# Reordering the first tiles of a two-stage conditional residual kernel: w0's table in two transfers, the slot wait later, filler matmuls on TensorE

## What was changed

w0 is stored in DRAM once for each of the four partition groups and comes in by two transfers to all 128 partitions, of half the slots each, instead of four to 32 partitions. On GpSimd the slots are waited for, and b_row_of computed, after the first two `add_identity`; the gather of tile 0's rows of B follows at once, that of tile 1 after the other two. The one-row bias matmuls of tile 1 move from ahead of `to_x2t(0)` to after the first half of tile 0, together with `to_x2t(1)`, and two filler matmuls into an unused part of PSUM stand behind `to_x2t(0)`. ScalarE converts x2t of tile 0 ahead of the second piece of w, and prepares tile 0's b_mid ahead of tile 1's A; VectorE makes b_t of tile 0 ahead of h. Transfers of x for tiles 2 to 5 are issued behind b0_all and no longer wait for GpSimd's gathers.

```diff
...
-        def s_rows(j):
-            return s_all[ROWS * j:ROWS * (j + 1), :, :].rearrange("p s d -> p (s d)")
+        def s_half(n):
+            return s_all[:, slots_of(n, 2), :].rearrange("p s d -> p (s d)")
...
             sp.dma_start(index[:], indices.rearrange("(a w) n -> a w n", a=1)).then_inc(index_in, 16)
-            for j in range(0, PER_TILE, 2):
-                sp.dma_start(s_rows(j), w0).then_inc(s_in, 16)
+            sp.dma_start(s_half(0), w0[:, 0:FEAT]).then_inc(s_in, 16)
             sp.dma_start(x_raw[0][:], x_tiles[0]).then_inc(x_in[0], 16)
...
                              lora_a[:, slots_of(n, PARTS), :]).then_inc(a_in[n], 16)
-            sp.dma_start(x_raw[2][:], x_tiles[2]).then_inc(x_in[2], 16)
             sp.dma_start(b0_all[:].rearrange("p s d -> p (s d)"),
                          biases[:, 0:SLOTS * ROWS].to_broadcast([P, SLOTS * ROWS])).then_inc(b0_in, 16)
-
-            sp.wait_ge(gathers_issued, 1)
-            for t in range(3, XS):
+            for t in range(2, XS):
                 sp.dma_start(x_raw[t][:], x_tiles[t]).then_inc(x_in[t], 16)
...
                     sp.wait_ge(x2t_made, t + 1)
+                    if t == 0:
+                        sp.wait_ge(fills_done, 1)
                     sp.dma_start(x_raw[t % XS][:], x_tiles[t + XS]).then_inc(x_in[t % XS], 16)
...
-            pool.wait_ge(slot_of_in, 16)
-            pool.wait_ge(rank_done, 1)
-            pool.tensor_scalar(b_row_of[:], slot_of[:], float(RANK), rank_f[:, 0:1], ALU.mult, ALU.add).then_inc(row_of_done, 1)
             pool.wait_ge(index_in, 16)
...
             add_identity(1)
+            pool.wait_ge(slot_of_in, 16)
+            pool.wait_ge(rank_done, 1)
+            pool.tensor_scalar(b_row_of[:], slot_of[:], float(RANK), rank_f[:, 0:1], ALU.mult, ALU.add).then_inc(row_of_done, 1)
+            pool.wait_ge(row_of_done, 1)
+            gather_b(0)
             add_identity(2)
             add_identity(3)
-            pool.wait_ge(row_of_done, 1)
-            gather_b(0)
             gather_b(1)
-            pool.memset(touched[:], 0.0).then_inc(gathers_issued, 1)
             lo_of_a(1)
...
             act.dma_start(bias_rows[:], biases).then_inc(rows_in, 16)
-            act.dma_start(s_rows(1), w0).then_inc(s_in, 16)
-            act.dma_start(s_rows(3), w0).then_inc(s_in, 16)
+            act.dma_start(s_half(1), w0[:, FEAT:]).then_inc(s_in, 16)
             act.dma_start(slot_of[:], slot_by_row).then_inc(slot_of_in, 16)
...
             hi_of_w(0)
+            first_hi_of_x2t(0)
             hi_of_w(1)
-            first_hi_of_x2t(0)
             hi_of_w(2)
...
             first_hi_of_x2t(1)
+            act.wait_ge(lo_rows_done, 1)
+            mid_of_b(0)
             for n in range(PARTS):
...
             hi_of_a(1)
-            act.wait_ge(lo_rows_done, 1)
-            mid_of_b(0)
...
             hi_of_ht(0)
-            hi_of_a(2)
+            mid_of_b(1)
             hi_of_x2t(2)
...
             place_w(3)
-            mid_of_b(1)
+            hi_of_a(2)
             for t in range(1, TILES):
...
             dve.wait_ge(eye_done, 1)
-            dve.wait_ge(s_in, 16 * PER_TILE)
+            dve.wait_ge(s_in, 16 * 2)
             place_first_w(0, of_first[0])
...
             lo_of_w(0)
+            first_lo_of_x2t(0)
             lo_of_w(1)
-            first_lo_of_x2t(0)
             lo_of_w(2)
...
             first_lo_of_a()
-            first_lo_of_x2t(1)
             dve.wait_ge(x2t_made, 1)
+            dve.wait_ge(fills_done, 1)
             place_first_w(2, of_first[2])
...
             dve.tensor_tensor(s_all[:], s_all[:], eye4[:].to_broadcast([P, SLOTS, ROWS]), ALU.add).then_inc(s_done, 1)
+            first_lo_of_x2t(1)
+            parts_of_b(0)
             dve.wait_ge(mask_done, 1)
...
             sum_x2t(2)
-            parts_of_b(0)
             parts_of_b(1)
...
             pe.wait_ge(ones_r_done, 1)
-            for t in range(2):
+            def first_to_x2t(t):
                 pe.wait_ge(b0_hi_done, t + 1)
...
                 part(x2t_ps[t][:], ones_r[:], first_b0[t][1][:].to_broadcast([1, CHUNKS, P]))
-            to_x2t(0)
+                to_x2t(t)
+
+            first_to_x2t(0)
+
+            for _ in range(FILL):
+                last = pe.matmul(out_ps[1][:, 1, 0:P], x_raw[0][:, 0:P], w_blk[0][:], start=True, stop=True)
+            last.then_inc(fills_done, 1)
...
             first_hi_by_hi()
-            to_x2t(1)
             first_lo_by_hi()
             first_hi_by_lo()
+            first_to_x2t(1)
             first_second_half()
...
-        'w0': given['L0_cond_weights'].transpose(1, 0, 2).reshape(ROWS, SLOTS * ROWS),
+        'w0': np.tile(given['L0_cond_weights'].transpose(1, 0, 2).reshape(ROWS, SLOTS * ROWS), (PER_TILE, 1)),
...
```

More of the change, by code:

```diff
@@ L17 @@
 W_PIECES = 4
+FILL = 2
 WROW = 2 * (HALF + HCOLS)
@@ L57, in build @@
         lane = sb("lane", [P, 1], i32)
-        touched = sb("touched", [P, 1])
         rank_i = sb("rank_i", [P, 1], i32)
@@ L117, in build @@
         b0_hi_done, b0_lo_done, a_first_in = sem("b0_hi_done"), sem("b0_lo_done"), sem("a_first_in")
-        gathers_issued = sem("gathers_issued")
         w_summed, w_hi_done, w_lo_done = sem("w_summed"), sem("w_hi_done"), sem("w_lo_done")
@@ L122, in build @@
         b_mid_done, b_done = sem("b_mid_done"), sem("b_done")
+        fills_done = sem("fills_done")
         x2t_made, x2t_summed, x2t_hi_done, x2t_lo_done = (sem(n) for n in (
```

## The computation

```python
# x (128, 32, 512); two index vectors of 128; 32 subjects, 32 slots, rank 16
def _L0_cond_ref(x, subjects, weights, biases):        # weights (32, 32, 32), biases (32, 1, 32)
    out = jnp.einsum('bct,bcd->bdt', x, weights[subjects])
    return out + jnp.transpose(biases[subjects], (0, 2, 1))

def _L1_cond_ref(x, adapter_mapping, W, b, lora_As, lora_Bs):   # W (512, 512), A (32, 512, 16), B (32, 16, 512)
    base_out = jnp.einsum('bti,oi->bto', x, W) + b
    lora_h = jnp.einsum('bti,bir->btr', x, lora_As[adapter_mapping])
    return base_out + jnp.einsum('btr,bro->bto', lora_h, lora_Bs[adapter_mapping]) * 2.0

x = x + _L0_cond_ref(x, itok_B_0_31, L0_w, L0_b)
x = x + _L1_cond_ref(x, itok_B_0_23, L1_W, L1_b, L1_A, L1_B)
```

## The kernel as it stood

| | |
|---|---|
| median of three runs | 166.93 us (166.79 to 169.21) |
| profiled execution | 167.97 us, its span in the trace 166.2 us |
| PE / PEld busy | 155.0 us (93%) / 151.0 us (91%) |
| DVE / ACT / POOL busy | 123.5 us (74%) / 98.3 us (59%) / 117.8 us (71%) |
| granted TensorE clock | 1.0 over the span |
| chain that ended last | PE 89%, DMA 3%, ACT 2%, DVE 1%, POOL 1% |

### Its profile

How to read it: one execution, slowest core, us unless ns; L and a number is a source line. 1 busy time by engine, 2 the same in 40 slices (tenths; PEclk the granted TensorE clock), 3 DMA queues, 4 the chain that set the end, 5 groups by cost and what they waited for, 6 DMA issues and landing times.

```text
span 166.2 us, 4302 instructions
## 1 busy us (share of the span) xinstructions
PE 155.0 (93%) x1158; PEld 151.0 (91%) x1158; DVE 123.5 (74%) x284; ACT 98.3 (59%) x352; POOL 117.8 (71%) x297
## 2 busy tenths in 40 slices
PE   3289969999999999999999999999999999999992
PEld 1069958999999999999999999999999999999991
DVE  3335739887887877788777878777887778788772
ACT  3335367757666766666666667666676676665510
POOL 1292887977888777777777887777877778875400
PEclk9999999999999999999999999999999999999999
DMA  5999745545555666646446556766655557345113
GB/s 124 339 280 371 249 132 167 201 91 177 157 176 179 193 189 189 186 158 213 116 131 192 172 179 186 189 189 191 143 187 160 144 171 170 127 115 128 63 63 126
DMA packets 14156, 28.74 MB, mean 173 GB/s; under 512 B 2482, under 2 KB 2739, under 8 KB 14132
## 3 DMA queue, kind: packets, MB, share of 16 engines
q1 hardware_dynamic: 11330, 19.80, 34.0%
q0 software_dynamic: 2560, 8.39, 22.7%
q10 hardware_dynamic: 242, 0.28, 0.7%
HBM read 20.08 MB, written 8.39 MB: 171 GB/s over the span
## 4 chain that ended last, share of the span: by engine, by line
PE 89%; DMA 3%; ACT 2%; issue 1%; ACTq 1%; DVE 1%; POOL 1%; POOLq 0%; DVEq 0%
PE out_ps L515 70%; PE x2t_ps L515 19%; DMA slot_of<-in_slot_by_row 3%; ACT b_mid L317 1%; ACT w_blk L323 1%; DVE b_t L450 0%; DVE x2t L428 0%; ACT w_cat L331 0%; ACT x2t_hi L304 0%; POOL first_b L264 0%; ACTq L289 0%; ACTq L291 0%; DVE out_sb L487 0%; POOLq L134 0%; ACTq L290 0%
## 5 line engine op out<-in xcount | busy, mean ns | idle before, releaser
L515 PE MATMUL out_ps<-w_cat,x2t_hi 128*128 128x256 f32 (+1 forms) x512 | 82.0, 303 | 0.7 <-ACT x2t_hi L304 0.7
L515 PEld LDWEIGHTS out_ps<-w_cat,x2t_hi 128*128 128x128 f32 x512 | 71.8, 192 | 1.0 <-ACT x2t_hi L304 1.0
L238 POOL TENSOR_TENSOR w_cat<-a_raw,w_cat 128x64 fp32r<-128x64 f32 x124 | 53.2, 460 | 27.4 <-ACT w_cat L331 27.4
L515 PE MATMUL out_ps<-w_cat,x2t_lo 128*128 128x256 f32 (+1 forms) x256 | 45.1, 299 | 0.0
L515 PEld LDWEIGHTS out_ps<-w_cat,x2t_lo 128*128 128x128 f32 x256 | 38.1, 192 | 0.0
L245 POOL DMA_INDIRECT b_raw<-in_lora_b,b_row_of x32 | 33.1, 1034 | 5.3 <-issue 5.3
L515 PE MATMUL x2t_ps<-w_blk,x_raw 128*128 128x128 f32 x256 | 35.5, 284 | 0.0
L515 PEld LDWEIGHTS x2t_ps<-w_blk,x_raw 128*128 128x128 f32 x256 | 33.7, 200 | 0.5 <-issue 0.5
L317 ACT ACTIVATE b_mid<-b_raw,lo_rows 128x512 fp32r<-128x512 f32 x32 | 23.2, 724 | 12.7 <-DVE b_t L450 12.5
L331 ACT CAST w_cat<-a_raw 128x64 fp32r x124 | 21.2, 241 | 15.1 <-PE out_ps L515 14.7
L300 ACT CAST x2t_hi<-x2t 128x512 fp32r<-128x512 f32 x30 | 18.6, 620 | 19.0 <-DVE x2t L428 19.0
(11 more groups left out here) (39 smaller groups left out, 67.6 us busy)
## 6 DMA issues: line engine op xcount, KB each, us to landing
x_raw<-in_x SPq DMA_DIRECT2D x32, 256.0 KB, 4.0
out<-out_sb SPq DMA_DIRECT2D x31, 256.0 KB, 3.7
w_raw<-in_w SPq DMA_DIRECT2D x4, 256.0 KB, 4.8
a_raw<-in_lora_a SPq DMA_DIRECT2D x4, 256.0 KB, 5.3
b_all<-in_biases SPq DMA_DIRECT2D x1, 512.0 KB, 6.9
b_raw<-in_lora_b,b_row_of POOLq DMA_INDIRECT x32, 4.1
s_all<-in_w SPq DMA_DIRECT2D x2, 128.0 KB, 3.1
s_all<-in_w ACTq DMA_DIRECT2D x2, 128.0 KB, 3.6
```

Source lines behind the costliest of these rows:

```text
L238: last = pool.tensor_tensor(a_place(1, t, j), a_of(slots[j]), a_place(0, t, j).bitcast(fp32), ALU.subtract)
L515: return pe.matmul(out_, left, right, start=start, stop=stop, skip_group_check=True)
```

## Forecast, written ahead of the run

The prediction took TensorE to bound the kernel from 30 us on, so only the start could shift: 3.2 + 1.1 + 1.0 - 0.5 = 4.8 us, giving 162.1 us, range 160.4 to 164.6 with 8 chances in 10.

## On the chip

Change in run time: -1.5%.

| | before | after |
|---|---|---|
| median | 167.44 us (166.79 to 169.21, 4 runs) | 165.16 us (164.78 to 165.53, 4 runs) |
| profiled span | 166.2 us | 163.4 us |
| PE / PEld busy | 155.0 / 151.0 us | 154.2 / 150.3 us |
| DVE / ACT / POOL busy | 123.5 / 98.3 / 117.8 us | 123.9 / 98.2 / 116.3 us |

The ratio is 0.9852, with a 95% interval of 0.9812 to 0.9892: the kernel is 1.5% faster. The forecast was 162.1 us, 160.4 to 164.6; the measured median lies 0.56 us above the range. A gain of over 2% had 0.75 of the chances, one within 2%, as measured, 0.21. The work per tile did not change, and the busy times differ by 1.5 us at most; what changed is the start.

What follows compares the result with a forecast made beforehand.

Steps and rivals of the forecast that it cites:

- The head, 3.2 us: At the start: GpSimd waits for the slots later, to_x2t of tile 0 moves from 10.05 to about 6.7, 3.2 us gained.
- The wait for b_t of tile 0, 1.1 us: At 23.35 us: about 1.1 of TensorE's 1.56 us wait goes, with b_t of tile 0 made before h.
- the faster matmuls, 1.0 us: Early matmuls: fillers close the gap behind tile 0, TensorE reaches full speed sooner, estimated gain 1.0 us.
- "0.5 us back": GpSimd's gather between the identities and its work per tile, which can't run far ahead, cost 0.5 us.
- The sum for the head start, 5.3 us: The three gains at the start, 3.2, 1.1 and 1.0 us, before the 0.5 us taken off.
- the slow one: At first tiles: w0 or w lands later, VectorE's s_all ahead of tile 1's low part holds TensorE; about 168.5 us.
- The mild one: At the start: w or tile 1's parts come little earlier than before; the kernel ends near 164 us.

## Review

### Why the prediction was half right: the head start came, a third of it was given back at tile 1

**Main cause.** The kernel went from 167.44 to 165.16 us because GpSimd no longer stands 5.19 us at the slots ahead of the bias rows that TensorE needs. With only that wait moved, in the kernel before, the kernel took 165.54 us (ratio 0.9839, 0.9771 to 0.9908, against 0.9852 for the whole change) and `to_x2t(0)`, TensorE's first work on x, started at 7.37 instead of 10.05 us; with everything but that, the kernel took 166.81 us (ratio 0.9963, 0.9931 to 0.9995). The lead of the changed kernel was 4.39 us at tile 0's product with B and 2.79 us at tile 1's, and 2.8 us is what the profiled span gained. The lost part is an order on ScalarE: ht_hi of tile 1 (the high part of its transposed h, which TensorE needs) stands behind b_mid of tile 2, which is made from that tile's gathered rows of B. With ht_hi put first at tile 1 the kernel took 163.10 us (ratio 0.9731, 0.9674 to 0.9788), and the whole 4.39 us was there at tile 1. The order is the one of the kernel before, where TensorE waited 0.16 us at this place; it came to cost 1.51 us once TensorE reached it 4.1 us earlier (24.03 instead of 28.17 us) and the gather of tile 2 was issued only 0.96 us earlier.

**What bounds the kernel.** The prediction said that TensorE alone bounds it from 30 us on and that the change can only shift the start. Right: from 30 to 150 us TensorE is busy 30.00 of every 30 us in both traces.

**The head, 3.2 us.** It named the right wait, the slots, and the next bound, w_blk of tile 0 at about 6.7 us. Measured 3.98 us (10.05 to 6.07): w_blk's first half was ready at about 6.0, since the wait for w0's table ended at 5.22 us instead of 5.83. The term was 0.8 us too small, a little of it in the sum itself: from 10.05 to 6.7 are 3.35 us.

**The wait for b_t of tile 0, 1.1 us, and the faster matmuls, 1.0 us.** Together 2.1 us were promised and the lead grew by 0.41 us, from 3.98 to 4.39. This is where the sum was furthest off. The 1.56 us wait for b_t did go, but a wait of 1.69 us ahead of tile 2's `to_x2t` came in its place. It was for x of tile 2, which the change queued behind the 512 KB of b0_all: with the transfers' order put back it was gone. The wait cost nothing in the end: the kernel without it took 165.18 us, since tile 1's wait for ht_hi came behind it. The early matmuls did become fast sooner, but from the start of `to_x2t(0)` to the end of tile 1's first half it took 10.85 us before and 10.32 us after, as this stretch now holds the fillers, 1.06 us, and the one-row bias matmuls of tile 1, 0.73 us, which stood ahead of it. What TensorE won, it then spent in the wait for x of tile 2: without fillers the kernel took 165.68 us, with the same ratio, 0.9852.

**"0.5 us back" for GpSimd.** This is the step that failed, in size and in place. The prediction took 0.5 us off because GpSimd, with its gather and its work per tile, could not run far ahead. The give-back was 1.6 us (4.39 less 2.79), and GpSimd was not short of throughput; it sat idle 5.25 us. The change put tile 0's b_mid, which needs that tile's gathered rows of B, ahead of tile 1's A on ScalarE, and the sum had no term for when that gather lands. It went out at 8.02 instead of 11.11 us, but took 7.62 us instead of 6.0, and landed at 15.6 instead of 17.1. The A of tile 1, at 16.34 us, therefore gained nothing on the 16.33 us of before, nor did GpSimd's low part (17.19 against 17.20), and tile 2's bias (18.29 against 19.32) and tile 2's gather (19.17 against 20.13) only about 1 us. ScalarE waits for this gather until 22.5 us, and only behind its b_mid, one block of w_blk and one A does it make ht_hi of tile 1. With tile 1's A put ahead of tile 0's b_mid again, the kernel took 164.04 us (ratio 0.9767, 0.9695 to 0.9838); the direct cure at ht_hi has the lower time, though the two intervals overlap.

The sum for the head start, 5.3 us, was 0.9 us above the 4.39 us measured at tile 0; another 1.1 us is that give-back, 1.6 us instead of 0.5. Together these are the 2.0 us between the 4.8 us forecast and the 2.8 us that the profiled span gained. The last 1.0 us of the miss is no step of the kernel: the rows came from an execution of 167.97 us, and the sum was taken off the median of three runs, 166.93 us, which a fourth run moved to 167.44.

Of the two other cases that the prediction named, the slow one (168.5 us, with w0 or w landing later) did not come: w_blk began at 5.22 instead of 5.83 us and the first conversion of w at 7.36 instead of 10.12, and TensorE had no wait for tile 1's low part. The mild one (164 us, with w or tile 1's parts hardly earlier) came in one part: x2t of tile 1 was converted at 13.23 instead of 15.77 us, but tile 1's A no earlier than before.

That a gather issued in the crowd is slow agrees with the Trainium skill, page "DMA: Bandwidth & Descriptors", section "Issuing engines are not separate DMA queues", which says that transfers of all engines run on the same 16 DMA engines and interleave. The trace of the changed kernel has 7.62 us for the gather issued at 8.02 us, with a DMA share of 0.89 and 0.92 over the stretches from 8 and from 12 us, and 3.32 us for the one issued at 19.17, with a share of 0.32, 0.13 and 0.84 in the stretches of 1 us from 19, 20 and 21 us. The share alone does not give the time: in the kernel before, at a share of 0.97 and 0.99 over the same two stretches, tile 0's gather took 6.0 us.

### What to carry to other kernels

When the head of a pipeline is pulled forward, go through each in-order engine and list what does not move with it: a transfer that is issued into a crowded stretch can land little earlier (here 3.1 us were won at the issue of tile 0's gather and 1.5 us at its landing), and what stands behind its consumer in an engine's order is held with it. Put what the bottleneck waits for (here ht_hi) ahead of work that waits for a transfer and is needed a tile later. A wait in front of the bottleneck is not a cost by itself: the 1.69 us wait for x of tile 2 was absorbed whole by the later one, and as long as that one stood, removing the first gained nothing. With the later wait gone (the kernel of 163.10 us) TensorE still waits 1.47 us for x of tile 2; whether that can now be gained, no run shows.

### What the runs showed of the hardware

The matmuls at the start are slow though the page gives a granted clock of 1.00: eight instructions of `to_x2t` took 2.08 us at first and 1.06 us later, in the same kernel. In the kernel before they became fast near 18 us, after the change near 10.7 us (four instructions took 1.05 us from 9.93 on and 0.67 us from 10.78 on), without fillers near 17.5 us. The Trainium skill, page "TensorE: Matmul & The Clock Gate", Part 1, says that TensorE starts at half rate and that activity releases it; the durations agree, the clock column of these stretches does not show it.

The column does show the reverse case. With only the slot wait moved, TensorE stood idle for 2.07 us ahead of tile 0's product with B, and in the profiled execution the granted clock then fell to 0.50, the 1.2 GHz level, for about 3 us. Stretches of that run: us; length; busy us (instructions) of PE, PEld, DVE, ACT, POOL; PEclk, DMA share, GB/s:

```profile
20.00:21.00 1.00, 0.00 (x0) 0.00 (x0) 0.80 (x2) 0.07 (x1) 0.60 (x2) 1.00 0.22 82
...
22.00:23.00 1.00, 1.00 (x9) 1.00 (x8) 0.00 (x0) 0.95 (x4) 1.00 (x3) 0.93 0.77 127
23.00:24.00 1.00, 1.00 (x6) 1.00 (x5) 0.65 (x1) 0.32 (x1) 1.00 (x5) 0.50 0.77 229
...
25.00:26.00 1.00, 1.00 (x7) 1.00 (x7) 0.96 (x3) 0.94 (x6) 0.87 (x1) 0.50 0.23 80
26.00:27.00 1.00, 1.00 (x9) 1.00 (x9) 0.53 (x2) 0.74 (x5) 0.99 (x5) 0.87 0.73 203
```

The fall came after TensorE had started again at 21.54. The durations go with it: the eight instructions of a `to_x2t` took 1.81 us from 24.70 on, against 1.05 us at 25.70 in the kernel before. That execution had a span of 165.2 us, the four others of the same kernel, at a mean clock of 1.00, 163.2 to 163.8, which is 1.4 to 2 us less. Idle times of 1.56 us in the kernel before and 1.69 us after the change were followed by no such fall in their traces. That the wait of 2.07 us set off the fall is not shown: the four others were not traced, and one execution of the changed kernel with the transfers' order put back had a mean clock of 0.986 and took 166.40 us against 165.08 to 165.25 for its three others, while in that kernel's own trace, of another execution, TensorE's longest wait behind its first 4 us was 1.61 us.
